# A state-space block with a quantised layer behind it: softplus bounded on ScalarE, and the state turned by VectorE and transfers instead of TensorE

## The edit

The cap goes from VectorE. In its place ScalarE works out relu(17 - v) from PSUM, with the bias 17 - dl_b prepared at the start, and then exp(17 - that), that is exp(min(v, 17)). The two halves of xn_hi and of xn_lo become one instruction of 128x1024 each. The TensorE transposes of s go; VectorE turns s in blocks of 32x32 into a buffer of its own, sixteen transfers between partitions, issued by SyncE ahead of the sixteen for the next input, bring it to token order, and GpSimd adds it to the residual rows in two instructions before VectorE adds the product. The first input is loaded by one transfer instead of four, and the second input after the weights of B.

```diff
@@ -34,7 +34,7 @@
 Q_EPS = 1e-5
 CLIP = float(np.float32(QB - Q_EPS))
 ROUND_MAGIC = 1.5 * 2.0**23
-EXP_CAP = 2.0**62
+SP_BOUND = 17.0
 BIG = 3.0e38
 
 EXP_LN_TABLE = "natural_log_exp_and_others"
...
@@ -118,6 +119,7 @@
         s_buf = sb("s_buf", [P, CD, L])
         s_hi = sb("s_hi", [P, CD, L], F32R)
         s_lo = sb("s_lo", [P, CD, L], F32R)
+        s_blk = sb("s_blk", [P, 4 * TT * CD * 32])
         gate = sb("gate", [P, CD, L])
         z_buf = sb("z_buf", [P, CD, L])
         z_hi = sb("z_hi", [P, CD, L], F32R)
...
@@ -142,6 +144,7 @@
 
         R1 = 8
         x1_extra = sb("x1_extra", [P, TT, XW])
+        s_tok = x1_extra[:, :, :].rearrange("p t d -> p (t d)")[:, 0:TT * D].rearrange("p (j f) -> p j f", j=4)
         x1_in = [temps[:, k * TT * XW:(k + 1) * TT * XW].rearrange("p (t d) -> p t d", t=TT) for k in range(4)]
         x1_in += [x1_extra[:, :, :], x1[:, 0, :, :], x1[:, 1, :, :],
                   runs[:, 0:TT * XW].rearrange("p (t d) -> p t d", t=TT)]
...
@@ -275,13 +279,24 @@
                         sp.dma_start(xnT[32 * j:32 * j + 32, :, g * P:(g + 1) * P],
                                      groups[32 * g:32 * g + 32, :, j, :]).then_inc(d_xT[r], 16)
 
-            for g in range(4):
-                sp.dma_start(x_in[32 * g:32 * g + 32, 0, :, :], x_plain[0, 32 * g:32 * g + 32]).then_inc(d_x[0], 16)
+            sp.dma_start(x_in[:, 0, :, :], x_plain[0]).then_inc(d_x[0], 16)
+            def move_s(n):
+
+                if absent(n):
+                    return
+                sp.wait_ge(v_sT, n + 1)
+                wait(sp, g_res, CD * n)
+                groups = s_blk[:, :].rearrange("p (g f) -> p g f", g=4)
+                for g in range(4):
+                    for j in range(4):
+                        sp.dma_start(s_tok[32 * g:32 * g + 32, j, :], groups[32 * j:32 * j + 32, g, :]).then_inc(d_sT, 16)
+
             w_dram = {"w1": w1T, "dl": dlT, "A": AT, "B": BT, "C": CT, "D": DT, "w2": w2T, "w3": w3T}
             for name, _, _ in NAMES:
                 sp.dma_start(raw[name], w_dram[name].rearrange("(k p) o -> p k o", p=P)).then_inc(d_w[name], 16)
                 if name == "w1":
                     sp.dma_start(cols[:, :], columns).then_inc(d_cols, 16)
+                if name == "B":
                     load_x(1, 1)
             sp.dma_start(raw_ffn[:, :, 0:D], ffn_w.rearrange("(k p) o -> p k o", p=P)).then_inc(d_wf, 16)
             sp.dma_start(g_row[:, :], gamma_row.partition_broadcast(P)).then_inc(d_rows, 16)
...
@@ -303,6 +318,7 @@
             def step(t, u):
                 load_residual(t - 2)
                 store_x1(t - 3, 1 - u)
+                move_s(t - 2)
                 if not absent(t + 1) and not (isinstance(t, int) and t == -1):
                     move_x(t + 1, 1 - u)
                 if not absent(t + 3):
...
@@ -325,6 +341,8 @@
             sp.wait_ge(g_hlo, HD * B)
             sp.wait_ge(a_hhi, HD * B)
             for n in range(5):
+                if n == 4:
+                    sp.wait_ge(g_res, CD * B)
                 sp.wait_ge(d_store[n % 2], nth(n, n % 2, 2))
                 load_x1(n, n)
             step(B + 2, 0)
...
@@ -439,18 +457,11 @@
 
                 if absent(n):
                     return
-                if half == 0:
-                    pe.wait_ge(a_s, CD * n + CD)
                 if absent(n + 2):
                     pe.wait_ge(a_gate, CD * n + half + 1)
                 else:
                     pe.wait_ge(v_conv, CD * (n + 2) + half + 1)
 
-                for e in range(2):
-                    for k in range(CD):
-                        pe.matmul(mb[:, half, e * D + k * P:e * D + (k + 1) * P],
-                                  s_buf[:, k, (2 * half + e) * P:(2 * half + e + 1) * P], ident[:, :],
-                                  is_transpose=True, start=(e == 0 and k == 0), stop=True, skip_group_check=True)
                 for k in range(CD):
                     if half == 0:
                         pe.wait_ge(a_zhi, CD * n + k + 1)
...
@@ -459,8 +470,9 @@
                         acc = mb[:, half, e * D:(e + 1) * D]
                         tok = slice((2 * half + e) * P, (2 * half + e + 1) * P)
                         for z, w in ((z_hi, w_hi), (z_hi, w_lo), (z_lo, w_hi)):
-                            done = pe.matmul(acc, z[:, k, tok], w["w3"][:, k, :], start=False, stop=True,
-                                             skip_group_check=True)
+                            done = pe.matmul(acc, z[:, k, tok], w["w3"][:, k, :], start=(k == 0 and e == 0 and w is w_hi
+                                                                                          and z is z_hi),
+                                             stop=True, skip_group_check=True)
                 done.then_inc(p_mix, 1)
 
             def step(t, u):
...
@@ -560,19 +572,29 @@
 
             split_hi_of(NAMES[0][0])
 
+            def below_bound(n, j):
+
+                if absent(n):
+                    return
+                if first(n):
+                    act.wait_ge(v_wlo, 2)
+                    act.wait_ge(v_spb, 2)
+                act.wait_ge(p_dl, HD * n + j + 1)
+                act.activation(softp[:, j % 2, :], hb[:, 3 * (j % 2), :], ACT.Relu, scale=-1.0,
+                               bias=sp_b[:, j:j + 1]).then_inc(a_relu, 1)
+
             def exp_u(n, j):
 
                 if absent(n):
                     return
-                if isinstance(n, int) and n == 0:
-                    act.wait_ge(v_wlo, 2)
-                act.wait_ge(p_dl, HD * n + j + 1)
-                act.activation(softp[:, j % 2, :], hb[:, 3 * (j % 2), :], ACT.Exp, bias=col("dl_b", j)).then_inc(a_exp, 1)
+                act.wait_ge(a_relu, HD * n + j + 1)
+                act.activation(softp[:, j % 2, :], softp[:, j % 2, :], ACT.Exp, scale=-1.0,
+                               bias=sp_b[:, HD:HD + 1]).then_inc(a_exp, 1)
 
             def ln_1p(n, j):
                 if absent(n):
                     return
-                act.wait_ge(v_cap, HD * n + j + 1)
+                act.wait_ge(a_exp, HD * n + j + 1)
                 act.activation(softp[:, j % 2, :], softp[:, j % 2, :], ACT.Ln, bias=1.0).then_inc(a_ln, 1)
 
             def decay(n, j):
...
@@ -593,21 +615,21 @@
                 if absent(n):
                     return
                 act.wait_ge(g_xnorm, n + 1)
-                wait(act, v_xnlo, CD * n)
+                wait(act, v_xnlo, n)
                 for i in range(TT):
                     done = act.activation(xn[:, i, :], x_in[:, r, i, :], ACT.Identity, scale=x_norm[:, 0, i:i + 1],
                                           bias=x_norm[:, 1, i:i + 1])
                 done.then_inc(a_xn, 1)
 
-            def xn_hi_of(n, r, c):
+            def xn_hi_of(n, r):
                 if absent(n):
                     return
                 if first(n):
-                    act.wait_ge(p_xT, CD * n + c + 1)
+                    act.wait_ge(p_xT, CD)
                 else:
                     act.wait_ge(d_xT[r], moved(n, r))
                 wait(act, p_w1, CD * n)
-                act.activation(xn_hi[:, c, :], mb[:, c, :] if first(n) else xnT[:, c, :], ACT.Copy).then_inc(a_xnhi, 1)
+                act.activation(xn_hi[:, :, :], mb[:, :, :] if first(n) else xnT, ACT.Copy).then_inc(a_xnhi, 1)
 
             def centre_tap(n, c):
 
...
@@ -641,6 +663,8 @@
                     act.wait_ge(v_init, 3)
                 act.wait_ge(p_ssm, CD * n + m + 1)
                 wait(act, p_mix, 2 * n)
+                if not hi:
+                    wait(act, v_sT, n)
                 out_, done = (s_hi, a_shi) if hi else (s_buf, a_s)
                 act.activation(out_[:, m, :], mb[:, m, :], ACT.Identity, bias=cd_b[:, m:m + 1]).then_inc(done, 1)
 
...
@@ -674,12 +698,13 @@
             split_hi_of("dl")
 
             def step(t, u):
+                below_bound(t - 1, 0)
+                xn_hi_of(t, u)
                 exp_u(t - 1, 0)
-                xn_hi_of(t, u, 0)
+                below_bound(t - 1, 1)
                 ln_1p(t - 1, 0)
+                hidden_hi(t - 2, u, 3)
                 exp_u(t - 1, 1)
-                hidden_hi(t - 2, u, 3)
-                xn_hi_of(t, u, 1)
                 if first(t):
                     split_hi_of("A")
                     split_hi_of("B")
...
@@ -688,12 +713,14 @@
                 ssm_out(t - 2, 0, False)
                 normalise_x(t + 1, 1 - u)
                 decay(t - 1, 0)
-                exp_u(t - 1, 2)
+                below_bound(t - 1, 2)
                 ssm_out(t - 2, 1, False)
                 ssm_out(t - 2, 1, True)
-                exp_u(t - 1, 3)
+                exp_u(t - 1, 2)
+                below_bound(t - 1, 3)
                 decay(t - 1, 1)
                 ln_1p(t - 1, 2)
+                exp_u(t - 1, 3)
                 ln_1p(t - 1, 3)
 
                 silu = not (absent(t) and absent(t - 2))
...
@@ -793,6 +820,10 @@
 
             x_stats(0, 0)
```

(66 more changed lines are left out.)

## The computation

```python
# x: (32, 512, 256) float32; D = 256, hidden H = 512
def attn(x):                        # on layernorm(x)
    x = silu(depthwise_conv3(x @ w1.T) + conv_b)
    delta = softplus(x @ dl_w.T + dl_b)
    A_bar = exp(-delta * (x @ A_w.T + A_b))
    h = cumsum((x @ B_w.T + B_b) * cumprod(A_bar, axis=1), axis=1)
    s = h @ C_w.T + C_b + x @ D_w.T + D_b        # the state, called s below
    return s + (s * silu(s @ w2.T)) @ w3.T
x1 = x + attn(layernorm(x))
out = x1 + ffn(layernorm(x1))       # ternary weights, activations scaled by the global maximum, clipped
```

## Where the time went without the edit

| | |
|---|---|
| measured, median of three | 1318.76 us |
| the profiled execution: its time, its span | 1320.69 us, 1318.7 us |
| busy: TensorE, VectorE | 1228.3 us (93%), 1271.5 us (96%) |
| busy: ScalarE, GpSimd | 927.7 us (70%), 549.3 us (42%) |
| VectorE block transposes of the input, 31, starts from 22.6 to 1052.1 us | median 1.236 us each |
| VectorE cap (L838), steps from 400 to 743 us, 40 | mean 0.621 us |
| ScalarE Exp from PSUM (L570), 128x512, steps near 600 us | mean 0.676 us |
| ScalarE xn_hi (L610), 128x512, near 600 us | mean 0.617 us |
| GpSimd h_lo (L1176), z_lo (L1184), 128x512 | mean 1.704 us, 1.301 us |
| a partition transfer of the input (xn from x_in), 32 KB | 1.9 us from issue to landing |

### Its profile

How to read it: one execution, slowest core, us unless ns; L and a number is a source line. 1 busy time by engine, 2 the same in 40 slices (tenths; PEclk the granted TensorE clock), 3 DMA queues, 4 the chain that set the end, 5 groups by cost and what they waited for, 6 DMA issues and landing times. The chain is left out here.

```text
span 1318.7 us, 20435 instructions
## 1 busy us (share of the span) xinstructions
PE 1228.3 (93%) x6029; PEld 1016.4 (77%) x6029; DVE 1271.5 (96%) x2080; ACT 927.7 (70%) x1516; POOL 549.3 (42%) x520
## 2 busy tenths in 40 slices
PE   3899999999999999999999999999999999746676
PEld 2678888888888888888888888888888888646676
DVE  6989999999999999999999999999999998789998
ACT  5667777777777777777777777777777776556575
POOL 1233443344344444344443344433443433435486
PEclk8999999999999999999999999999999999978799
DMA  6212112111222212222222121121222110326686
GB/s 172 68 34 63 57 57 63 61 61 61 61 61 62 64 48 64 64 64 64 64 64 64 49 63 60 52 63 61 61 61 61 46 48 33 108 96 198 193 275 204
DMA packets 104291, 104.54 MB, mean 79 GB/s; under 512 B 12352, under 2 KB 95296, under 8 KB 104256
## 3 DMA queue, kind: packets, MB, share of 16 engines
q1 hardware_dynamic: 104256, 104.13, 25.8%
HBM read 54.15 MB, written 33.69 MB: 67 GB/s over the span
## 5 line engine op out<-in xcount | busy, mean ns | idle before, releaser
L1176 POOL TENSOR_TENSOR h_lo<-temps,h_hi 128x512 fp32r<-128x512 f32 x128 | 216.8, 1704 | 229.1 <-ACT h_hi L590 229.1
L1184 POOL TENSOR_TENSOR z_lo<-z_buf,z_hi 128x512 fp32r<-128x512 f32 x64 | 82.0, 1301 | 225.8 <-ACT z_hi L657 225.8
L863 DVE TENSOR_TENSOR_SCAN temps<-temps 128x512 f32<-128x512 f32 x128 | 165.5, 1293 | 0.1
L883 DVE TENSOR_TENSOR_SCAN temps<-temps 128x512 f32<-128x512 f32 x128 | 154.9, 1210 | 0.0
L582 ACT ACTIVATE temps<-temps 128x512 f32<-128x512 f32 x128 | 80.7, 630 | 64.2 <-DVE temps L863 61.3
L576 ACT ACTIVATE temps<-temps 128x512 f32<-128x512 f32 x128 | 76.9, 626 | 64.2 <-DVE temps L838 64.0
L358 PE MATMUL hidden_banks<-xs_hi,dl_hi 128*128 128x512 f32 x256 | 101.9, 398 | 12.5 <-DVE xs_lo L939 10.9
L1162 POOL TENSOR_SCALAR x_tmp<-x_mv 128x4 f32<-128x4 f32 x32 | 27.5, 859 | 200.5 <-DVE x_mv L979 200.5
L424 PE MATMUL misc_banks<-h_hi,C_hi 128*128 128x512 f32 x256 | 103.3, 404 | 3.5 <-POOL h_lo L1176 3.0
L590 ACT ACTIVATE h_hi<-temps 128x512 fp32r<-128x512 f32 x128 | 77.0, 624 | 36.3 <-DVE temps L883 36.3
L358 PE MATMUL hidden_banks<-xs_hi,A_hi 128*128 128x512 f32 x256 | 101.7, 397 | 0.0
(11 more groups left out here) (166 smaller groups left out, 3855.1 us busy)
## 6 DMA issues: line engine op xcount, KB each, us to landing
x_scratch<-x SPq DMA_DIRECT2D x32, 516.0 KB, 2.7
x_in<-x SPq DMA_DIRECT2D x128, 128.0 KB, 2.6
x_res<-x SPq DMA_DIRECT2D x32, 512.0 KB, 3.4
xn<-x_in SPq DMA_DIRECT2D x496, 32.0 KB, 1.9
temps<-x_scratch SPq DMA_DIRECT2D x16, 516.0 KB, 4.6
x<-x_scratch SPq DMA_DIRECT2D x8, 516.0 KB, 4.5
out<-xn SPq DMA_DIRECT2D x8, 512.0 KB, 3.2
out<-x_res SPq DMA_DIRECT2D x8, 512.0 KB, 3.2
```

The costliest lines, as they stand in the source:

```text
L863: dve.tensor_tensor_scan(out=cumul[:, j % 2, :], data0=delta[:, j % 2, :], data1=delta[:, j % 2, :], initial=0.0, op0=ALU.add, op1=ALU.byp ...
L883: dve.tensor_tensor_scan(out=hsum[:, j % 2, :], data0=gated[:, j % 2, :], data1=gated[:, j % 2, :], initial=0.0, op0=ALU.add, op1=ALU.bypa ...
L1176: pool.tensor_tensor(h_lo[:, r, j, :], hsum[:, j % 2, :], h_hi[:, r, j, :].bitcast(F32), ALU.subtract).then_inc(g_hlo, 1)
L1184: pool.tensor_tensor(z_lo[:, m, :], z_buf[:, m, :], z_hi[:, m, :].bitcast(F32), ALU.subtract).then_inc(g_zlo, 1)
```

## Measured

The edit cost 10.4% of the run time.

The changed kernel takes 1455.73 us (median of six, 1445.5 to 1460.24) beside 1317.57 us for the kernel before: a ratio of 1.104, 95% interval 1.100 to 1.109. The forecast, 1354 us within 1308 to 1400, had the side right and the size wrong: the kernel lost 138 us, not 36.

What follows compares the result with a forecast made beforehand. The prediction took one loop through VectorE, ScalarE and GpSimd, and TensorE as the bound: 1.16 + 0.55 + 0.8 - 0.80 - 0.35 - 0.2 = +1.2 us a step, +36 us over 30 steps, giving 1354 us, range 1308 to 1400.

Steps and rivals of the forecast that it cites:

- the loop that ties the steps together: VectorE to the last hidden-state scan, h_hi and h_lo, TensorE's state product, s_hi: already closed to 0.2 us.
- SyncE's queue: State's sixteen transfers go first; if as slow as the input's, step grows 2.5 to 3 us, about 1400 us.
- the gain that both full engines seemed to promise: TensorE loses transposes of about 0.35 us twice a step; VectorE swaps four caps, 2.2 us, for a 1.2 us transpose.
- The listed work: Changes inside the loop: 1.16 + 0.55 + 0.8 - 0.80 - 0.35 - 0.2 = +1.2 us a step, +36 us over 30 steps.
- the block transpose of the state: On VectorE, inside the loop: the transpose of s adds 1.16 us from start to start.
- the second half of xn_lo: On VectorE, now ahead of the scan: adds 0.55 us to the loop.
- the wait for its high part xn_hi: In the loop: about 0.8 us, as xn_hi follows a Relu and is one instruction of about 1.0 us.
- the two caps in the loop: On VectorE: of four removed caps only two lie in the loop, saving 0.80 and 0.35 us.
- 0.2 us of slack: Between s_hi's end at 631.80 us and the split of s at 631.99; subtracted from the loop's added time.
- its rivals: Slow SyncE transfers, about 1400 us; or VectorE fills waits, TensorE sets the step, 1298 us (faster by over 0.5%: 0.21).
- the sum: Loop terms added up: +1.2 us a step, over 30 steps +36 us, predicting 1354 us.
- the 33.6 us that the prediction gave for TensorE alone: Step length if VectorE fills its waits with loop work and TensorE alone sets the step; kernel takes 1298 us.

Runs made afterwards that it cites:

- The softplus half by itself: Kernel before with ScalarE's Relu and Exp replacing caps, xn_hi and xn_lo whole, loads reordered; TensorE still turns the state: 1314.68 us, ratio 1.003.

## Looking back

### Why the prediction was right in its direction and wrong in its size

**Main cause.** The kernel went from 1317.57 to 1455.73 us because turning the state by VectorE, transfers and GpSimd put two new constraints on the loop that ties the steps together, and either one holds the time without the other. The first is a collision: GpSimd's two additions of the state run when VectorE splits xs into its low parts, and each split takes 1.73 us instead of 0.68; behind them GpSimd's h_lo is ahead of VectorE's scan, which takes 2.30 us instead of 1.22. The second is SyncE's queue: sixteen more transfers, 10.1 us of issue, go ahead of the next input's sixteen. With the additions cut to 4 elements the kernel took 1457 us; with fifteen of the state's sixteen transfers out and the additions whole and held to the time of the splits, 1448 us; with both out, 1380 us. What removing one gives back is taken by the other and by TensorE's clock.

The averages of 25 steady steps show it. VectorE's stretch runs from the second split of s to the last scan of the hidden state, the rest from there through ScalarE, GpSimd and TensorE to the next split; the last column counts the steps in which TensorE's granted clock falls to 0.5 within the rest.

| kernel | VectorE's stretch | rest | step | clock fell |
|---|---|---|---|---|
| before | 22.99 us | 11.74 us | 34.73 us | 0 of 25 |
| changed | 27.04 us | 12.21 us | 39.25 us | 9 |
| additions whole, 15 of 16 transfers out | 27.05 us | 12.25 us | 39.30 us | 13 |
| additions cut, transfers whole | 25.92 us | 13.34 us | 39.26 us | 25 |
| both out | 24.23 us | 12.90 us | 37.14 us | 22 |

**That the loop, not the busy engines, sets the time: right.** The prediction set aside the gain that both full engines seemed to promise, and followed one loop: VectorE from the second split of s to the last scan of the hidden state, then the high and low parts of the hidden state, h_hi on ScalarE and h_lo on GpSimd, TensorE's state product and the next split. Of the 4.5 us by which the step grew, 4.05 lie in VectorE's stretch and 0.5 in the rest. The eight transposes taken from TensorE are outside the loop: in the changed kernel TensorE waits 3.2 us in the step read (2.02 and 1.21) and longer in others, so the time that they left free found no use.

**The listed work, forecast at +1.2 us a step: right, for those terms.** They were the block transpose of the state (1.16), the second half of xn_lo, the low part of the normalised input (0.55), the wait for its high part xn_hi (0.8), less the two caps in the loop (1.15) and 0.2 us of slack. The slack lies in the rest of the loop, which is 0.2 us shorter (11.5) in the steps at full clock; on VectorE the terms make 1.36 us. With additions and transfers out its stretch was 24.2 us against 23.0. The wait for xn_hi was 0.70 us. The softplus half by itself made no difference (1314.7 beside 1316.0 us).

**What GpSimd's additions do to VectorE had no term: the step that failed.** GpSimd was 42% busy, and the prediction gave its two additions no cost and named none among its rivals. They cost the other engine: 3.39 - 1.27 = 2.1 us in the two splits and 2.30 - 1.22 = 1.1 us in the scan, 3.2 us of a step. Against it stands a saving of about 0.3 us, as a later scan falls from 1.53 to 1.21 us. With the 1.2 us by which VectorE's stretch grows without additions and transfers that makes 1.2 + 3.2 - 0.3 = 4.1 us, where 4.05 were read. The kernel before already had the hint: there the split of xs, xs_lo, starts first (610.45 us, GpSimd at 611.05), and GpSimd's two h_lo beside it take 4.16 us, where one by itself takes 1.30. The collision is not of one instruction alone: with the additions moved to VectorE the splits were short again, but each addition took 1.75 us beside GpSimd's h_lo, where two together took 1.29 us with GpSimd idle; that kernel took 1479 us. The Trainium skill, "SBUF — State Buffer", section "SBUF: two separate sides", says that VectorE and GpSimd share a pair of ports under an exclusive lock, that a VectorE instruction with two SBUF inputs contends with a GpSimd one that reads SBUF, and that whichever starts first keeps the pair to its end. By that rule the split, with both inputs in SBUF, has to wait, and the convolution's taps, with one in PSUM, do not. The trace agrees: beside GpSimd's z_lo two taps took 1.46 us, and 1.39 us in the kernel before at 50.03 us, where GpSimd was idle.

**SyncE's queue: named, but priced as a single alternative.** The prediction said that if the state's transfers issued as slowly as the input's, the input would land late and the kernel take about 1400 us. They did issue at 0.63 us each. In the changed kernel xn_hi nonetheless did not wait for a transfer, since the collision had made everything on VectorE later by more. It waited 1.30 us for one as soon as the additions were cut, and VectorE's stretch fell only to 25.9 us; the queue gone too, it fell to 24.2. Of two delays in parallel the longer one counts, not their sum, so undoing one shows little.

**TensorE's clock: not priced.** Where TensorE waits longer, its granted clock falls in most steps. With only the additions cut it waited 3.38 us for h_lo, the clock was 0.50 from 700 to 704 us (1.2 of 2.4 GHz), and the products behind the wait cost 2.5 us more, inside the loop. With the transfers out as well the wait was 2.10 us and the cost 1.4 us, in 22 of 25 steps, which is why that kernel took 1380 and not the 1355 us that the sum gives. In the changed kernel the fall comes in some steps after the wait for xs_lo (0.57 from 686 to 690 us), where VectorE is later still and the rest of the loop stays at 11.5 us. In nine of 25 steps it comes after the wait for h_lo (2.81 us, then 0.60 from 738 to 742 us), and the rest is 12.9 to 14.4 us: 0.7 us a step on average, against 11.5.

**Still open.** What the clock costs was read by comparing steps of one kernel with and without its fall, and no run took it away. No run kept GpSimd's additions whole at a time when VectorE has nothing to lose by them, so what such an order would give is not shown.

### What to carry to other kernels

When two engines look full, find the loop that closes from one step to the next and price a change by what it puts into that loop; work removed outside of it is worth nothing. Before giving an idle GpSimd a pass over SBUF, look at which VectorE instructions will run beside it, and price those that read both inputs from SBUF as slowed, here by 1.1 us for each GpSimd instruction of 128x512 that runs beside them. Sixteen small transfers are 10 us of an in-order queue, so ask what stands behind them; and when undoing one suspect changes nothing, undo both before acquitting either. Read several steps before saying where a step's time goes: one step of the changed kernel showed nothing of what the clock costs in the next.

### What the runs showed of the hardware that was not expected

- Two 128x512 subtractions of VectorE with both inputs in SBUF took 3.39 us beside GpSimd's additions and 1.27 us when they had started ahead of GpSimd's h_lo. It goes both ways: GpSimd's pair of additions cut to 4 elements took 3.07 us beside VectorE's xs_lo and 0.36 us beside VectorE's taps, which read PSUM:

```profile
674.55 0.36 POOL L1221 TENSOR_TENSOR x_res<-x_res,x_extra 128x4 f32<-128x4 f32 x2
```

- Transfers of 32 KB between partitions issue at 0.63 us each in pieces of 1 KB as in pieces of 512 bytes (10.06 and 10.23 us for sixteen), while one store of 516 KB issues in 0.37 us.
- Waits of 2 to 3.4 us on TensorE were in most steps followed by products at 0.43 us instead of 0.23 us, five to thirteen of them. Not in all: with additions and transfers out, a wait of 2.10 us had no such fall in three of 25 steps. In the changed kernel steps of 38.5 and 40.1 us alternate for that reason from 668 us on: where the clock falls at the earlier wait, TensorE comes later to the next one, waits 1.21 us instead of 2.81, and keeps its clock.
- The steps of the kernel before are 34.75 us apart in the steady part (598.02 to 632.77 us between two stores of SyncE's queue); the 34.3 us told above, an average from the first step on, was low, and so was the 33.6 us that the prediction gave for TensorE alone.
